# A two-layer graph network on one core: tables cleared during the sort, first factors of outer products in PSUM, results stored in blocks, last weights loaded one stage earlier

## The diff under test

The tables are cleared in 27 portions inside the sort's loop, one for every four groups. The weights of the last stage are loaded at the start of the second edge pass into places that both stages leave free. ScalarE copies the first factors of a tile's outer products into PSUM bank 6, and VectorE reads them there; the sum of the products moves to bank 7 and the last three matmuls of a tile wait until it is kept. Each block of five tiles is added to `xs` by itself and stored by itself.

```diff
+                def clear_rows(g):                      # SyncE, in the sort's loop
+                    k, u = g.off // 4, g.off % 4
+                    if not isinstance(g.i, int):
+                        if u != 1:
+                            return
+                        n = Group(g.i, 2, 1, CLEARED)
+                    elif k == 2 and u > 1:
+                        n = Group(0, u - 2, 1, CLEARED)
+                    elif k == GE // 4 - 1 and u < 3:
+                        n = Group(0, CLEARED - 3 + u, 1, CLEARED)
+                    else:
+                        return
+                    for table, width in [(proj_rows, PW)] + [(t, D) for t in aggs]:
+                        sp.dma_start(table.rearrange("(p j) c -> p j c", p=P)[:, bass.ds(n.number(1), 1), :],
+                                     zeros[:, 0:width].unsqueeze(1)).then_inc(rest_cleared, 16)
...
                     make_rows(g, store_made)
+                    clear_rows(g)
...
-                sp.dma_start(proj_rows.rearrange("(p j) (k c) -> p (j k) c", p=P, k=4),   # first edge pass
-                             zeros[:, 0:PW // 4].unsqueeze(1).broadcast_to([P, SLOTS // P * 4, PW // 4])
-                             ).then_inc(rest_cleared, 16)
-                for k in range(T):
-                    sp.dma_start(aggs[k].rearrange("(p j) c -> p j c", p=P), zeros.unsqueeze(1).broadcast_to([P, MSG_ROWS // P, D])
-                                 ).then_inc(rest_cleared, 16)
...
                 for g in range(2):                      # second edge pass, SyncE
                     load(Group(0, g, 4, GE))
+                sp.wait_ge(cleared5, 1)
+                ld = lambda a, b: weights5_loaded(sp.dma_start(a, b, allow_slow_non_contiguous=True))
+                for name, at, n, v in (("wu000", 0, Q0 // 128, CS), ("wu110", Q0 // 128, Q1 // 128, CV)):
+                    us = w[name].rearrange("(c a) v w -> a v c w", a=128 // v)
+                    for k in range(128 // v):
+                        ld(wQ[k * v:(k + 1) * v, at * CS:(at + n) * CS].rearrange("p (c w) -> p c w", c=n), us[k])
+                ld(raw_Y[0:CS, 0:YW // 2], w["wu011"].rearrange("u v w -> u (v w)"))
...
             def _(pool):
+                nc.gpsimd.memset(room[:, w5_at:w5_end], 0.0).then_inc(cleared5, 1)
...
                 load(Group(0, 0, 1, NBLOCK))            # last stage, SyncE
-                sp.wait_ge(cleared5, 2)
-                (the loads of the weights, as above)
                 for c in range(1, NBLOCK):
                     load(Group(0, c, 1, NBLOCK))
-                sp.wait_ge(stored, 1)
-                sp.dma_start(out.rearrange("(p j) c -> p j c", p=P), xs[:, :, :]).then_inc(stored, 16)
-                sp.wait_ge(stored, 17)
+                for c in range(NBLOCK):
+                    n = slice(NJ * c, NJ * c + NJ)
+                    wait(sp, block_added, Group(0, c, 1, NBLOCK))
+                    sp.dma_start(out.rearrange("(p j) c -> p j c", p=P)[:, n, :], xs[:, n, :]).then_inc(blocks_stored, 16)
+                sp.wait_ge(blocks_stored, 16 * NBLOCK)
...
                     if half == 0:                       # q000, VectorE
                         wait(dve, q_turned, j.back(1))
-                    l, r = outer_product(of(x0a0, j, slice(n * half, n * half + n)), of(x0a0, j, slice(CS, 2 * CS)))
+                        wait(dve, lifted, j)
+                    l, r = outer_product(ps[0:P, 6, n * half:n * half + n], of(x0a0, j, slice(CS, 2 * CS)))
...
+                def add_block(c):
+                    last = Group(c.i, NJ * c.off + NJ - 1, NJ, NT)
+                    wait(dve, z_summed, last)
+                    wait(dve, tile_kept, last)
+                    at = bass.ds(c.number(NJ), NJ)
+                    s, made = xs[:, at, 0:CS], outs[:, at, :]
+                    nc.vector.tensor_tensor(s, s, made[:, :, 0:CS], ALU.add).then_inc(block_added.sem, 1)
+                    v = xs[:, at, CS:D].rearrange("p j (c k) -> p j k c", k=3)
+                    nc.vector.tensor_tensor(v, v, made[:, :, CS:D].rearrange("p j (k c) -> p j k c", k=3), ALU.add
+                                            ).then_inc(block_added.sem, 1)
+                    wait(dve, block_added, c, 1)
+                    nc.vector.tensor_tensor(v, v, slots[:, at, :, :], ALU.add).then_inc(block_added.sem, 1)
...
+                    if u == 1 and block_of(j).back(1).exists():
+                        add_block(block_of(j).back(1))
...
-                    l, r = outer_product(of(x1, j, slice(0, CV)),
+                    l, r = outer_product(ps[0:P, 6, CS:CS + CV],
                                          a1x1[:, bass.ds(j.number(1), 1), 0, 0:CV].rearrange("p o c -> p (o c)"))
...
-                (additions of all 25 tiles to xs, after the last tile)
+                add_block(Group(0, NBLOCK - 1, 1, NBLOCK))
...
+                def lift(j):                            # ScalarE
+                    wait(act, q_started, j.back(1))
+                    settle(act, 3)
+                    keep(ps[0:P, 6, 0:CS], of(x0a0, j, slice(0, CS)), lifted)
+                    keep(ps[0:P, 6, CS:CS + CV], of(x1, j, slice(0, CV)), lifted)
...
                     for k in range(QUADS):
+                        if k == QUADS - 1 and j.ahead(1).exists():
+                            lift(j.ahead(1))
                         wait(act, q_turned, j, k)
...
-                    keep(sumT, ps[:, 6, 0:P], sum_kept)
+                    keep(sumT, ps[:, 7, 0:P], sum_kept)
...
-                        ins = nc.tensor.matmul(ps[r:r + CS, 6, 0:P], wQ[:, n * CS:(n + 1) * CS], qT[k % 3][:, c * P:(c + 1) * P],
+                        ins = nc.tensor.matmul(ps[r:r + CS, 7, 0:P], wQ[:, n * CS:(n + 1) * CS], qT[k % 3][:, c * P:(c + 1) * P],
...
+                    wait(pe, sum_kept, j)
                     nc.tensor.matmul(o, catT, wLA, start=True, stop=False)
                     nc.tensor.matmul(o, x1T[0:96, :], wLB[0:96, :], start=False, stop=True)
-                    wait(pe, sum_kept, j)
                     nc.tensor.matmul(o[:, 0:CS], sumT, both, start=False, stop=True, skip_group_check=True).then_inc(tile_made.sem, 1)
```

More of the change, by code:

```diff
@@ L306, in build @@
         wPs, wPv, wMA, wMB = part(128), part(CV), part(CV + 384), part(128)
-        zeros = part(D)[0:P]
+        zeros = part(PW)[0:P]
         rank_at = part(NT, I32)[0:P]
@@ L333, in build @@
         node_weights_loaded, node_weights_scaled = Count(sem("node_weights_loaded"), 16), sem("node_weights_scaled")
-        starts_made = sem("starts_made")
+        starts_made, zeros_made = sem("starts_made"), sem("zeros_made")
         tables_stored, rest_cleared = sem("tables_stored"), sem("rest_cleared")
@@ L337, in build @@
         cleared3 = sem("cleared3")
-        settled = [sem("pool_settled"), sem("sync_settled"), sem("tensor_settled")]
+        settled = [sem("pool_settled"), sem("sync_settled"), sem("tensor_settled"), sem("scalar_settled")]
         dst_loaded = sem("dst_loaded")
@@ L358, in build @@
         CHUNKS16 = GE * T // 16
+        CLEARED = SLOTS // P
         def chunk(c):
@@ L502, in body @@
                     make_rows(g, store_made)
+                    clear_rows(g)
+                sp.wait_ge(zeros_made, 1)
                 sort_steps(sp, body)
@@ L519, in _ @@
                 nc.gpsimd.memset(zero_row, 0.0).then_inc(consts_made, 1)
+                nc.gpsimd.memset(zeros, 0.0).then_inc(zeros_made, 1)
                 nc.gpsimd.iota(pcol_i[:, :], pattern=[[0, 1]], base=N, channel_multiplier=1).then_inc(pool_step, 1)
@@ L965, in _ @@
                     load(Group(0, g, 8, GE))
-                sp.wait_ge(cleared3, 2)
+                sp.wait_ge(cleared3, 1)
                 ld = lambda a, b: weights3_loaded(sp.dma_start(a, b, allow_slow_non_contiguous=True))
@@ L1001, in _ @@
                 nc.gpsimd.memset(room[:, keep_at:keep_at + 640 + 2 * CV], 0.0).then_inc(cleared3, 1)
-                nc.gpsimd.memset(zeros, 0.0).then_inc(cleared3, 1)
                 nc.gpsimd.memset(sg, 0.0).then_inc(places_cleared, 1)
@@ L1514, in _ @@
             def _(sp):
-                sp.wait_ge(rest_cleared, 16 * (1 + T))
+                sp.wait_ge(rest_cleared, 16 * (1 + T) * CLEARED)
             @block.gpsimd
@@ L1530, in _ @@
                                                  ).then_inc(total_gathered[j // NJ], 16)
-                pool.wait_ge(rest_cleared, 16 * (1 + T))
+                pool.wait_ge(rest_cleared, 16 * (1 + T) * CLEARED)
                 for c in range(NBLOCK):
@@ L1701, in build @@
         ident_b, ident_h = part(64, BF16), part(64, F16)
+        Q0, Q1 = CS * CS, CV * CV
+        CHUNKS = (Q0 + Q1) // 128
+        QUADS = CHUNKS // 4
+        YW = 2 * CV * CV
+        w5_at = cut["at"]
+        wQ = part(CHUNKS * CS)
+        wLA, wLB = part(D), part(D)
+        raw_Y = part(YW)
+        w5_end = cut["at"]
+        cleared5, weights5_loaded = sem("cleared5"), Count(sem("weights5_loaded"), 16)
```

(38 more changed lines are left out.)

## What the kernel has to compute

```python
edge_index = jnp.stack([src, dst])
h = jnp.maximum(_layernorm(x, axis=-1), 0.0)
x = x + _L0_gnn_ref(h, edge_attr_16, edge_attr_4, ..., edge_index)   # attention over edges
h = jnp.maximum(_layernorm(x, axis=-1), 0.0)
x = x + _L1_gnn_ref(h, edge_index, edge_attr_4, node_vec1, ...)

# _L1_gnn_ref, its end:
agg = jax.ops.segment_sum(msgs, row, num_segments=N)
a0, a1 = _split(agg)              # (N, 64), (N, 32, 3)
x0, x1 = _split(node_features)
out0 = (einsum('eu,ev,uvw->ew', x0, a0, wu000)
        + INV_SQRT3 * einsum('euk,evk,uvw->ew', x1, a1, wu110)) / sqrt(fan0)
out1 = (einsum('eu,evk,uvw->ewk', x0, a1, wu011)
        + einsum('euk,ev,uvw->ewk', x1, a0, wu101)) / sqrt(fan1)
ud0, ud1 = _lin(x0, x1, lu0, lu1)
return node_features + _merge(out0 + ud0, out1 + ud1)
```

## Where the time went without the edit

| | |
|---|---|
| time, median of 3 | 4469.06 us (4467.81 to 4479.61) |
| profiled execution, its own time | 4459.48 us |
| its span in the trace | 4457.7 us |
| mean granted TensorE clock | 0.914 of full |
| busy: PE, DVE, ACT, POOL | 81%, 67%, 47%, 56% |
| sort's loop | about 110 to 640 us |
| first edge pass | from 644 us |
| last stage | from 3853 us to the end |

### Profiler output for the unedited kernel

The page is one execution under the profiler, slowest core; times in us unless marked ns, Lnnn a source line. Parts: engine busy times, 40 slices in busy tenths (PEclk is TensorE's granted clock), DMA queues, the critical chain, the costliest instruction groups (busy, mean ns, idle before and its releaser), DMA issues. The chain is left out here.

```text
span 4457.7 us, 82826 instructions
## 1 busy us (share of the span) xinstructions
PE 3615.5 (81%) x18610; PEld 2194.8 (49%) x18610; DVE 2997.1 (67%) x7732; ACT 2100.7 (47%) x7925; POOL 2486.4 (56%) x1919
## 2 busy tenths in 40 slices
PE   4888853499989999999999999866878788388786
PEld 3666641244444444454454454334555555255554
DVE  8666641266656665666666566446888888599998
ACT  4444422254545545555555555225666666333332
POOL 2777760344434434443443443055888888688887
PEclk9999996699999999999999999668999999798988
DMA  2111113212222212221221222027999989500000
GB/s 52 28 28 28 29 40 99 77 48 53 58 51 54 58 48 51 55 55 48 57 57 50 52 59 52 27 58 188 195 197 200 200 192 201 98 15 15 14 0 19
DMA packets 419262, 324.24 MB, mean 73 GB/s; under 512 B 184001, under 2 KB 347468, under 8 KB 418717
## 3 DMA queue, kind: packets, MB, share of 16 engines
q1 hardware_dynamic: 298215, 204.53, 16.5%
q0 software_dynamic: 120752, 116.79, 14.5%
HBM read 215.36 MB, written 105.72 MB: 72 GB/s over the span
## 5 line engine op out<-in xcount | busy, mean ns | idle before, releaser
L1021 POOL DMA_INDIRECT room<-src_rows,room x416 | 404.8, 973 | 1119.8 <-DMA room<-in_order 845.7
L1230 ACT ACTIVATE room<-ps 128x164 f32<-128x164 f32 (+7 forms) x1105 | 430.8, 409 | 879.3 <-PE ps L1440 421.2
L1763 POOL DMA_INDIRECT aggs<-room x416 | 656.4, 1578 | 161.4 <-issue 80.1
L1075 DVE TENSOR_TENSOR room<-ps,room 128x512 f32<-128x512 f32 x520 | 329.0, 682 | 347.1 <-PE ps L1347 346.7
L1021 POOL DMA_INDIRECT room<-dst_rows,room x416 | 461.3, 1109 | 140.6 <-issue 140.6
L540 POOL DMA_INDIRECT in_order<-room x416 | 409.8, 985 | 217.6 <-issue 122.8
L1064 DVE SCALAR_TENSOR_TENSOR room<-ps,room 128x128 f32<-128x128 f32 (+1 forms) x1664 | 455.4, 335 | 109.7 <-PE ps L1364 85.3
L1364 PE MATMUL ps<-room 96*128 96x480 f32 x832 | 384.4, 584 | 1.4 <-DVE room L1064 1.4
L1280 ACT ACTIVATE room<-ps,room 128x32 f32<-128x32 f32 (+1 forms) x1664 | 328.9, 314 | 90.1 <-PE ps L1355 90.1
L2182 ACT ACTIVATE room<-ps 128x500 f32<-128x500 f32 (+1 forms) x350 | 169.9, 499 | 362.9 <-PE ps L2231 308.7
L1876 PE MATMUL ps<-room 128*128 128x352 f32 x832 | 325.3, 474 | 0.0
(11 more groups left out here) (298 smaller groups left out, 7785.2 us busy)
## 6 DMA issues: line engine op xcount, KB each, us to landing
room<-proj_rows SPq DMA_DIRECT2D x416, 272.0 KB
sums<-room SPq DMA_DIRECT2D x416, 82.0 KB
room<-in_order SPq DMA_DIRECT2D x208, 52.0 KB, 2.0
aggs<-room SPq DMA_DIRECT2D x4, 2109.4 KB
room<-aggs SPq DMA_DIRECT2D x20, 390.6 KB
proj_rows<-room SPq DMA_DIRECT2D x1, 7171.9 KB
in_order<-room POOLq DMA_INDIRECT x416, 2.1
room<-src_rows,room POOLq DMA_INDIRECT x416
```

The costliest lines, as they stand in the source:

```text
L1021: nc.gpsimd.indirect_dma_start(to[b][:, t * D:(t + 1) * D], None, table, bass.IndirectOffsetOnAxis(ap=e_pay[q][:, t, c:c + 1].bitcast(I32) ...
L1075: nc.vector.tensor_tensor(by_tile(prod[k]), ps[:, at:at + 2, 256 * half:256 * half + 256].rearrange("p b (i e) -> p b i e", i=2), by_tile( ...
L1230: nc.scalar.activation(out_, in_, ACT.Copy, scale=scale).then_inc(ev.sem, 1)
L1763: nc.gpsimd.indirect_dma_start(aggs[t], bass.IndirectOffsetOnAxis(ap=m_first[k.off % 4][:, t:t + 1], axis=0), m_msg[b][:, t, :], None, com ...
```

## A guess before measuring

It took separate limits in three places: SyncE's queue in the first pass, TensorE with ScalarE in the tiles, additions and store at the end. 130 + 13 + 22 + 17 - 5 - 8 = 169; 4469 - 169 = 4300 us, range 4250 to 4345.

## Measured

Run time went down by 3.3%.

The changed kernel takes 4324.16 us (median of 4 runs, 4317.86 to 4334.74) against 4474.34 us before (4 runs, 4467.81 to 4480.64): a ratio of 0.9667, with a 95% interval of 0.9640 to 0.9693, or 150 us less. The profiled execution has a span of 4332.9 us against 4457.7 us. It was the longest of the changed kernel's runs and that of before was shorter than all its timed runs, so the two spans differ by 125 us only; the table splits those 125 us. The node stage is no term of the change: in all eight traces it took 117 to 123 us.

A forecast was written before the change was run, and what follows sets the result against it.

The forecast's parts named there:

- the main term: First edge pass: clears hold SyncE's queue ahead of edge loads; 130 us gained of GpSimd's 151.6 us wait.
- the sort: Sort's loop: a clearing portion takes 5.5 us, about the 5 us between two loads; charged only 5 us.
- the price of the weights: Second edge pass: 1.5 MB of weights in 256-byte pieces join transfers already 90% busy; 8 us lost.
- the tiles: Last stage's tiles: 22 us gained, as TensorE and ScalarE nearly fill a tile and waits for VectorE total 45 us.
- The weights: Last stage's start: weights loaded earlier save 13 us of waiting; their loads cost the second pass 8 us.
- about half of TensorE's waiting for VectorE: Tiles: of TensorE's 45 us of waits for VectorE's products, half a wait stays by the blocks' table sums.
- a later start of the last matmuls: Tiles: last matmuls wait for the kept sum, lengthening the chain by about 0.5 us a tile, 12 us.
- The end: After the last tile: a fifth of 8 us additions and 17 us store leaves some 8 of 25; 17 gained.

## Looking back

### Why the prediction was right, and which of its terms were not

It forecast 4300 us, 169 less than 4469; measured were 4324 us, 150 less than the 4474 us of the runs beside it. The direction and the main term held, and the main term, 130 of the 169 us, kept the total in its range. Three terms were mis-sized, each to the side of less gain: the sort, the price of the weights, and the tiles, where the sum itself was wrong and a cost was left out.

**The main cause: the clears stood ahead of the edge loads in SyncE's queue.** Before, SyncE spent 145.7 us issuing four of the five clearing transfers (146.7 us with the fifth; the forecast put the 145.7 us down to all five). The load of the fourth group left after them at 803.51 us, and GpSimd stood still for 151.6 us. TensorE stood still for 136.1 us, as its next row in the kernel before shows:

```profile
841.61 0.66 PE L1393 MATMUL ps<-ident,room 128*128 128x128 f32 x2 [136.09 <-DVE room L1041]
```

Moving the clears into the sort, with nothing else changed, took the kernel from 4472 to 4362 us (ratio 0.9748, 0.9730 to 0.9766). Leaving them in the same pass but behind the loads, in 27 portions, gave 4332 us in one run. So five large transfers ahead of the loads were the cost, and not the writing of their bytes; whether the later place or the smaller size alone would have been enough was not tried. In that one run this was also 30 us better than clearing in the sort, 17 of them because the sort kept its old length.

The forecast counted 130 us of the stall, since the groups already gathered kept TensorE busy at first; its 136.1 us bear that out. The first pass became only 120 us shorter in the changed kernel's trace: TensorE was idle in it for 140 us less (181.6 instead of 321.3), but busy for 19 us longer with the same 8931 matmuls (1974.2 instead of 1955.0). That second part differs from run to run. In the five other traces with the same code in this pass TensorE was idle for 180 to 184 us, and busy for 1951.6 us at a mean granted clock of 0.93 up to 1979.6 us at 0.91; the pass took 2135 to 2163 us.

**The sort: forecast +5 us, measured +16.6 us. This step failed at two places.** The forecast said that a portion of 0.58 MB takes about the 5 us between two loads and so hardly delays the next one. For the portions issued in the loop, four groups apart, this held: from the second to the third last store of sorted rows, the changed kernel fell only 1.6 us further behind. But the diff puts two portions into neighbouring groups at the start and three at the end, where the load of one group stands behind the portion of the one before. TensorE waited 5.7 us for edges at the start and 8.05 us at the end, and GpSimd 9.25 us there. With no two portions in neighbouring groups TensorE's waits for edges fell from 15.7 to 2.3 us, and the sort was 13.0 us shorter, 3.6 us above the kernel before. The rows of the diff showed it; the forecast worked with the average.

**The weights: forecast 13 gained and 8 lost, measured 14.2 gained and 12.8 lost.** The start of the last stage fell from 33.7 to 19.6 us. The second pass took 829.2 to 831.6 us in the four traces with the weights' loads in it (mean 830.4) and 814.4 to 820.2 us in the four without (mean 817.6). With the weights moved back the second pass took 819.3 us and the last stage's start 36.4 us. That the loads would cost the second pass time was right, the price too low. The forecast argued from transfers that were already 90% busy; SyncE also issues the twelve loads ahead of the third group's, for 15.5 us, and which of the two sets the price was not tried. The move is worth a few microseconds at most.

**The tiles: forecast 22 gained, measured 11.9. Here the sum was wrong, and a cost was left out.** The forecast saw that an operand in PSUM frees both VectorE and GpSimd, that TensorE and ScalarE fill nearly the whole tile, and that about half of TensorE's waiting for VectorE would go: of 45.5 us, 23.2 were left. It also named a later start of the last matmuls, 12 us, and 9.3 were measured. But 22 us is already the half of 45; with the 12 us taken off some 10 would have been left (20, if what stays is half of the 26.9 us of waits at the blocks). TensorE's waits account for the measured gain: 22.3 us less for VectorE, 9.3 more for the kept sum and 1.0 more for ScalarE elsewhere, 12.0 us in all. What then fills the tiles is TensorE's own work, 456.3 us, and its waits for ScalarE, 51.2 us, together 507.5 of 533.8 us.

With the factors in SBUF again the tiles took 563.4 us, so the factors in PSUM are worth 29.6 us: 21.0 us of TensorE's waits for VectorE (44.2 instead of 23.2), 6.9 us of its own work at a granted clock of 0.90 instead of 0.91, and small rests. What the forecast did not count is that the block sums now stand between two tiles' products on VectorE; it priced them only at the end. With them moved behind the last tile the tiles took 518.4 us, 15.4 less: 9.5 us of waits for VectorE (13.7 instead of 23.2) and 6.7 us of TensorE's own work at a granted clock of 0.92 instead of 0.91, less small rests. Inside the loop each sum is also three times as long as at the end, as GpSimd's products run beside it. The timeline of the changed kernel, a block inside and the last one (start, us, engine, line):

```profile
4240.79 1.75 DVE L2159 TENSOR_TENSOR xs<-xs,room 125x320 f32<-125x320 f32 x1
...
4242.13 4.56 POOL L2083 TENSOR_TENSOR room<-room 125x1024 f32<-125x1024 f32 x2
...
4242.46 2.51 DVE L2161 TENSOR_TENSOR xs<-xs,room 125x480 f32<-125x480 f32 x1
...
4245.01 2.35 DVE L2164 TENSOR_TENSOR xs<-xs,room 125x480 f32<-125x480 f32 x1
...
4325.15 0.49 DVE L2159 TENSOR_TENSOR xs<-xs,room 125x320 f32<-125x320 f32 x1 [0.52 <-ACT room L2211]
4325.56 0.79 DVE L2161 TENSOR_TENSOR xs<-xs,room 125x480 f32<-125x480 f32 x1
4326.39 0.80 DVE L2164 TENSOR_TENSOR xs<-xs,room 125x480 f32<-125x480 f32 x1
```

The same three additions take 6.6 us beside GpSimd and 2.1 us without it.

**The end: forecast 17 gained, measured 16.6.** One block is left to add and to store after the last tile. The time from the last sum to the store fell from 8.0 to 2.6 us and the store from 16.9 to 5.7, each to a third. The forecast spoke of a fifth, which would be 5 of 25 us, and took 8 without a reason for the difference; that 8.3 were measured is partly luck. Read together with the tiles, the sums by blocks bring nothing in these runs: with all sums at the end, still stored in blocks, the end was 12.2 us longer and the tiles 15.4 us shorter.

### What to carry to other kernels

A large transfer that nothing waits for soon can still cost nearly its full length, if loads that are needed soon stand behind it in the same queue: look at what the queue issues next, and cut the transfer into portions put behind the loads, with room between any two of them. When work moves off the end into a loop, price it in the loop's conditions, on the engine that is nearly full there, and with the neighbour that slows it. And when VectorE and GpSimd slow each other, as here, moving one operand into PSUM speeds up both, but the gain ends at the next chain, here TensorE's with ScalarE's.

### What the runs showed of the hardware that was not expected

Beside GpSimd, small additions lost more for their length than large products. A 125x320 addition with both inputs in SBUF took 0.49 us alone and 1.75 us beside GpSimd, 3.6 times as long. A large product took 3.03 us on average with both inputs in SBUF and 2.28 us with one input in PSUM, and GpSimd's own product fell from 3.70 to 2.14 us. Rows of the kernel before show that the neighbour made the product slow, and not the reading from SBUF: it took 3.57 us beside GpSimd and 2.27 us while GpSimd stood idle, up to 3946.38 us.

```profile
3905.48 2.39 POOL L2069 TENSOR_TENSOR room<-room 125x1024 f32<-125x1024 f32 x1 [1.27 <-DVE room L2117]
...
3906.45 3.57 DVE L2105 TENSOR_TENSOR room<-room 125x2048 f32<-125x2048 f32 x1
...
3937.37 2.27 DVE L2105 TENSOR_TENSOR room<-room 125x2048 f32<-125x2048 f32 x1
...
3946.38 5.75 POOL L2069 TENSOR_TENSOR room<-room 125x1024 f32<-125x1024 f32 x2 [9.63 <-DVE room L2117]
```

The ends of these rows tell what the slowing is made of. The product that began at 3906.45 us ended 2.15 us after the GpSimd instruction beside which it began, and so did all 41 of the kernel's 50 large products that began beside one; the other nine took 2.27 to 2.29 us. In the changed kernel the additions of the four blocks inside the tiles ended 0.35 us (125x320) and 0.66 to 0.68 us (125x480) after such an instruction. By these times VectorE waits for the running GpSimd instruction to end and then takes little less than its own time alone, so even a small addition pays for the rest of a GpSimd product.

The Trainium skill, "SBUF — State Buffer", section "Who interferes with whom", says that a VectorE instruction with two SBUF inputs contends with a GpSimd instruction that reads SBUF, and that one with at most one SBUF input does not, outside the 2-port perf modes, which a `tensor_tensor` does not have. The traces agree: VectorE's products with one input in PSUM took 2.27 to 2.29 us whether GpSimd worked or not.

TensorE's clock moves the tiles too. The same eight matmuls with `wY` of a tile took 3.70 us at a granted clock of 1.00, its 2.4 GHz level, and 5.40 us at a mean of 0.68, between that and the 1.2 GHz level. The higher one came in the tile after TensorE had waited 5.55 us for a delayed VectorE and then gone through its quads. From the windows of the changed kernel (stretch, length, then busy us and count of PE, PEld, DVE, ACT and POOL, clock, share of DMA, GB/s):

```profile
3967.50:3971.20 3.70, 3.66 (x10) 1.69 (x11) 3.70 (x3) 0.00 (x0) 3.62 (x3) 1.00 0.00 0
3986.20:3991.60 5.40, 5.38 (x10) 2.28 (x11) 2.45 (x2) 0.00 (x0) 3.09 (x2) 0.68 0.00 0
```

What brings the clock down in the normal tile was not tried.
